# Splitting the first tokens batch by batch, keeping the residual on ScalarE alone, and making one mask per body

## The diff under test

Four things are changed. ScalarE and VectorE split batches 0 to 3 batch by batch (four chunks of 128 tokens in one instruction) in place of chunk by chunk, and the key and value projection of step s (s below 4) waits for its own batch alone. The adapter's mask of the second half (`mask_down(1)`) moves ahead of the low parts of batches 1 to 3. ScalarE copies all eight batches of the residual to acc, four before it squares the first queries and four behind, where VectorE had copied the odd ones. VectorE makes one attention mask in each of the bodies -2 to 5, behind rotate_q, in place of two groups of four in body -2.

```diff
@@ -207,7 +207,7 @@
         up_done, x1_ready = sem("up_done"), sem("x1_ready")
         x1_hi, x1_lo, x1_lo_rest = sem("x1_hi"), sem("x1_lo"), sem("x1_lo_rest")
         resid_turned = sem("resid_turned")
-        resid_kept = [sem("resid_kept_act"), sem("resid_kept_dve")]
+        resid_kept = sem("resid_kept")
 
         w_hi_ready, w_lo_dve, w_lo_pool = sem("w_hi_ready"), sem("w_lo_dve"), sem("w_lo_pool")
 
@@ -359,6 +359,8 @@
                     pe.wait_ge(acc_done, (s - 4).count(1, 1))
                 else:
                     pe.wait_ge(q_squared, (s - 1).count(1, 1))
+                if s.at < NB // 2:
+                    pe.wait_ge(x1_lo, s.at + 1)
                 if s.at == NB // 2 - 1:
                     pe.wait_ge(x1_lo_rest, CH)
                 if s.batch == 0:
@@ -457,19 +459,17 @@
                 for b in range(NB):
                     pe.wait_ge(x1_ready, CH * (b // 4 + 1))
                     if b >= 2:
-                        pe.wait_ge(resid_kept[b % 2], b // 2)
+                        pe.wait_ge(resid_kept, b - 1)
                     for c in range(CH):
                         last = nc.tensor.transpose(turn_ps[:, b % 2, c * P:(c + 1) * P], xt[:, c, b * P:(b + 1) * P], ident)
                     last.then_inc(resid_turned, 1)
-                for kept in resid_kept:
-                    pe.wait_ge(kept, NB // 2)
+                pe.wait_ge(resid_kept, NB)
 
             pe.wait_ge(lora_b_loaded, 16)
             lora_down(0)
             pe.wait_ge(lora_a_loaded, 16)
             lora_up(0)
             lora_down(1)
-            pe.wait_ge(x1_lo, CH)
 
             def body(i):
                 before, after, ahead = i - 1, i + 1, i + 2
@@ -588,6 +588,12 @@
             nc.scalar.preload_act_table_set("natural_log_exp_and_others")
 
             def split_input(t):
+                if t == 0:
+                    act.wait_ge(x1_ready, CH)
+                    for b in range(NB // 2):
+                        rows = slice(b * P, (b + 1) * P)
+                        nc.scalar.activation(xt_hi[:, :, rows], xt[:, :, rows], ACT.Copy).then_inc(x1_hi, 1)
+                    return
                 for c in range(CH):
                     act.wait_ge(x1_ready, t * CH + c + 1)
                     cols = slice(t * 512, (t + 1) * 512)
@@ -597,7 +603,7 @@
 
                 for b in batches:
                     act.wait_ge(resid_turned, b + 1)
-                    nc.scalar.activation(acc[:, b, :], turn_ps[:, 0, :], ACT.Copy).then_inc(resid_kept[0], 1)
+                    nc.scalar.activation(acc[:, b, :], turn_ps[:, b % 2, :], ACT.Copy).then_inc(resid_kept, 1)
 
             for piece in range(KV_PIECES):
                 split_weights(0, piece, None)
@@ -625,7 +631,7 @@
                 if i.at == -2:
                     split_input(1)
                     act.wait_ge(rope_ready, 1)
-                    keep_residual((0, 2))
+                    keep_residual(range(0, NB // 2))
                 if in_used:
                     split_weights(i.group + 1, 0, i + 2)
                     split_weights(i.group + 1, 1, i + 2)
@@ -643,7 +649,7 @@
                 if ahead.real:
                     use_q(ahead)
                 if i.at == -2:
-                    keep_residual((4, 6))
+                    keep_residual(range(NB // 2, NB))
                 if after.real:
                     exponentials(after, 2)
                 if i.real:
@@ -834,12 +840,13 @@
                 sum_input(0, c)
             for piece in range(KV_PIECES):
                 lo_weights(nc.vector, w_lo_dve, 0, piece)
-            for c in range(CH):
-                dve.wait_ge(x1_hi, c + 1)
-                cols = slice(0, TOK // 2)
-                nc.vector.tensor_tensor(xt_lo[:, c, cols], xt[:, c, cols], xt_hi[:, c, cols].bitcast(F32),
+            for b in range(NB // 2):
+                dve.wait_ge(x1_hi, b + 1)
+                rows = slice(b * P, (b + 1) * P)
+                nc.vector.tensor_tensor(xt_lo[:, :, rows], xt[:, :, rows], xt_hi[:, :, rows].bitcast(F32),
                                         ALU.subtract).then_inc(x1_lo, 1)
-            mask_down(1)
+                if b == 0:
+                    mask_down(1)
             for piece in range(KV_PIECES, IN_PIECES):
                 if piece not in POOL_PIECES:
                     lo_weights(nc.vector, w_lo_dve, 0, piece)
@@ -861,7 +868,7 @@
                 if ahead.real:
                     turn_blocks(ahead)
                 if i.at == -1:
-                    dve.wait_ge(mask_ready, 3)
+                    dve.wait_ge(mask_ready, 2)
                     dve.wait_ge(x1_lo_rest, CH)
                     dve.wait_ge(resid_turned, NB)
                 if in_used_before:
@@ -881,17 +888,12 @@
                     invert_sum(after, 1)
                 if in_used:
                     lo_weights(nc.vector, w_lo_dve, i.group + 1, 0)
-                if i.at == -2:
-                    mask_keys(range(0, NB // 2))
                 if i.real:
                     lo_probs(i, 2)
                 if ahead.real:
                     rotate_q(ahead)
-                if i.at == -2:
-
-                    for b in range(1, NB, 2):
-                        dve.wait_ge(resid_turned, b + 1)
-                        nc.vector.tensor_copy(acc[:, b, :], turn_ps[:, 1, :]).then_inc(resid_kept[1], 1)
+                if i.at + 2 < NB:
+                    mask_keys(range(i.at + 2, i.at + 3))
                 if i.real:
                     lo_probs(i, 3)
                 if after.real:
@@ -899,8 +901,6 @@
                     mask_scores(after, 3)
                 if ahead.real:
                     newton(ahead, slice(0, REP), q_guessed, q_newton, q_scale_ready)
-                if i.at == -2:
-                    mask_keys(range(NB // 2, NB))
                 if after.real:
                     invert_sum(after, 2)
                 if i.real:
```

## The program it belongs to

```python
def _L0_cond_ref(x, A, B, adapter_ids):
    Bx = jnp.einsum('bni,bri->bnr', x, B[adapter_ids])
    return jnp.einsum('bnr,bor->bno', Bx, A[adapter_ids]) * SCALING     # SCALING = 1.0

def _L1_cond_ref(x, Wq, Wk, Wv, Wo, q_norm_w, k_norm_w, k_cache, v_cache, block_table, cache_seqlens):
    q, k, v = ...                        # x against Wq, Wk, Wv
    q = _rope(_rmsnorm(q, q_norm_w), pos)
    k = _rope(_rmsnorm(k, k_norm_w), pos)
    kc, vc = ...                         # 512 cached rows of each batch, gathered by block_table
    valid = ...                          # cached keys below cache_seqlens, and all 128 new ones
    scores = jnp.einsum('bqhd,bkhd->bhqk', q, k_all) * SCALE
    scores = jnp.where(valid[:, None, None, :], scores, -1e+30)
    o = jnp.einsum('bhqk,bkhd->bqhd', jax.nn.softmax(scores, axis=-1), v_all)
    return jnp.einsum('bse,de->bsd', o.reshape(bsz, seqlen, HQ * D), Wo)

x = x + _L0_cond_ref(x, L0_cond_A, L0_cond_B, itok_B_3_7)
x = x + _L1_cond_ref(x, ...)
```

## Baseline

| | before |
|---|---|
| time, median of 3 runs | 1141.56 us (1140.98 to 1142.79) |
| the profiled execution: its own time, its span | 1141.41 us, 1139.6 us |
| PE, PEld, DVE busy | 1103.6 us (97%), 964.2 us (85%), 912.2 us (80%) |
| ACT, POOL busy | 758.0 us (67%), 739.8 us (65%) |
| the chain that ended last | PE 93%, DVE 2%, ACT 1%, DMA 1%, issue 1% |
| 20 to 30 us: PE busy, granted clock | 2.94 of 10 us, 0.70 |
| 30 to 40 us: PE busy, granted clock | 8.67 of 10 us, 0.95 |
| 40 to 50 us: PE busy, granted clock | 6.17 of 10 us, 0.66 |
| 50 to 60 us: PE busy, granted clock | 6.94 of 10 us, 0.83 |
| 90 to 110 us: PE busy, granted clock | 20.00 of 20 us, 1.00 |

### Profiler output for the unedited kernel

How to read it: one execution, slowest core, us unless ns; L and a number is a source line. 1 busy time by engine, 2 the same in 40 slices (tenths; PEclk the granted TensorE clock), 3 DMA queues, 4 the chain that set the end, 5 groups by cost and what they waited for, 6 DMA issues and landing times.

```text
span 1139.6 us, 20496 instructions
## 1 busy us (share of the span) xinstructions
PE 1103.6 (97%) x6464; PEld 964.2 (85%) x6464; DVE 912.2 (80%) x2664; ACT 758.0 (67%) x2144; POOL 739.8 (65%) x845
## 2 busy tenths in 40 slices
PE   4789999999999999999999999999999999999997
PEld 2578888888888888888888888888888888888885
DVE  8778788877878878887888788787787878878784
ACT  3376676666767667666767667676676766676663
POOL 7675666665767567576676667666676756766651
PEclk9799999999999999999999999999999999999999
DMA  6224223233233323332232422424224322322220
GB/s 230 66 56 128 59 56 112 61 107 75 56 106 95 92 61 79 87 115 55 74 103 49 128 67 46 112 69 117 56 66 112 103 74 66 92 67 66 65 66 28
DMA packets 184588, 94.65 MB, mean 83 GB/s; under 512 B 138016, under 2 KB 171424, under 8 KB 182560
## 3 DMA queue, kind: packets, MB, share of 16 engines
q1 hardware_dynamic: 175264, 59.78, 20.7%
q0 software_dynamic: 9216, 33.56, 9.7%
HBM read 74.44 MB, written 18.87 MB: 82 GB/s over the span
## 4 chain that ended last, share of the span: by engine, by line
PE 93%; DVE 2%; ACT 1%; DMA 1%; issue 1%; POOL 0%; SPq 0%; POOLq 0%; DVEq 0%; ACTq 0%
PE score_ps L405 19%; PE proj_ps L339 13%; PE proj_ps L341 13%; PE proj_ps L340 13%; PE turn_ps L419 12%; PE o_ps L339 7%; PE o_ps L341 6%; PE o_ps L340 6%; PE turn_ps L394 2%; PE score_ps L385 1%; PE turn_ps L462 0%; DMA kv_raw<-kv,rows_now 0%; PE score_ps L451 0%; DVE pt_lo L726 0%; DMA key_rows<-kv_raw 0%
## 5 line engine op out<-in xcount | busy, mean ns | idle before, releaser
L983 POOL TENSOR_SCALAR probs<-probs,row_inv 128x640 f32<-128x640 f32 x256 | 208.1, 816 | 236.6 <-DVE row_inv L748 236.4
L564 ACT ACTIVATE probs<-probs,row_bias,inv_rms 128x640 f32<-128x640 f32 x256 | 235.3, 919 | 86.0 <-DVE row_bias L743 85.5
L559 ACT ACTIVATE pt_hi<-turn_ps 128x512 fp32r<-128x512 f32 x320 | 188.5, 590 | 155.1 <-PE turn_ps L419 155.1
L726 DVE TENSOR_TENSOR pt_lo<-turn_ps,pt_hi 128x512 fp32r<-128x512 f32 x320 | 216.6, 682 | 36.3 <-ACT pt_hi L559 31.9
L736 DVE CUSTOM_DVE_ANT_0 probs<-score_ps,mask 128x640 f32<-128x640 f32 x256 | 209.0, 816 | 9.0 <-PE score_ps L405 1.2
L339 PE MATMUL proj_ps<-wqkv_hi,xt_hi 128*128 128x256 f32 (+1 forms) x512 | 179.7, 351 | 7.1 <-DVE xt_lo L840 7.1
L419 PE MATMUL turn_ps<-const,probs 128*128 128x128 f32 x1280 | 181.5, 272 | 1.4 <-POOL probs L983 1.2
L341 PE MATMUL proj_ps<-wqkv_hi,xt_lo 128*128 128x256 f32 (+1 forms) x512 | 173.9, 340 | 0.0
L340 PE MATMUL proj_ps<-wqkv_lo,xt_hi 128*128 128x256 f32 (+1 forms) x512 | 172.3, 337 | 0.0
L419 PEld LDWEIGHTS turn_ps<-const,probs 128*128 128x128 f32 x1280 | 152.9, 140 | 20.4 <-POOL probs L983 1.4
L339 PE MATMUL o_ps<-pt_hi,v_hi 128*128 128x512 f32 x320 | 132.9, 415 | 6.4 <-DVE pt_lo L726 5.2
(11 more groups left out here) (108 smaller groups left out, 2342.2 us busy)
## 6 DMA issues: line engine op xcount, KB each, us to landing
key_rows<-kv_raw SPq DMA_DIRECT2D x64, 256.0 KB, 2.6
w_raw<-w_qkv SPq DMA_DIRECT2D x7, 1536.0 KB, 6.9
lora_bt<-key_rows SPq DMA_DIRECT2D x128, 64.0 KB, 2.5
down<-key_rows SPq DMA_DIRECT2D x128, 64.0 KB, 2.5
w_raw<-w_o SPq DMA_DIRECT2D x8, 1024.0 KB, 5.3
out<-acc SPq DMA_DIRECT2D x8, 256.0 KB, 2.2
probs<-x_t SPq DMA_DIRECT2D x2, 512.0 KB, 4.9
probs<-x_t SPq DMA_DIRECT2D x1, 1024.0 KB, 10.5
```

Of the source, the lines that this page charges most:

```text
L559: nc.scalar.activation(pt_hi[:, (s.at + k) % 2, :], turn_ps[:, k % 2, :], ACT.Copy).then_inc(p_hi, 1)
L564: nc.scalar.activation(row, row, ACT.Exp, bias=row_bias[:, s.slot, h:h + 1], scale=inv_rms[:, s.slot, h:h + 1], accum_out=row_sum[:, s.slo ...
L726: nc.vector.tensor_tensor(pt_lo[:, slot, :], turn_ps[:, k % 2, :], pt_hi[:, slot, :].bitcast(F32), ALU.subtract).then_inc(p_lo, 1)
L983: nc.gpsimd.tensor_scalar(row, row, row_inv[:, s.slot, h:h + 1], 1.0, ALU.mult, ALU.mult).then_inc(p_scaled, 1)
```

## Forecast, written ahead of the run

TensorE was taken as busy without a gap past 90 us, so savings at its waits between 20 and 54 us should last. Earlier first scores gave 7 us, less 0.5 for masks: 1141.6 - 6.5 = 1135.1 us, range 1131.0 to 1139.3.

## Timing with the edit

Change in run time: -0.8%.

The changed kernel took 1132.55 us (1132.35 to 1132.77, 4 runs) beside 1141.44 us for the kernel before in the same comparison: 8.9 us less, ratio 0.992 with a 95% interval of 0.9907 to 0.9932. The profiled execution has a span of 1130.6 us, 9.0 us less than before.

What follows compares the result with a forecast made beforehand.

Steps and rivals of the forecast that it cites:

- The step on the first projection: First projection's 7.1 us wait for four low parts: begins about 5 us earlier, 2 to 2.5 us of it carrying on.
- The step on the residual: TensorE's turning, 3.9 us wait for VectorE's first residual copy: residual ends 1.5 to 6 us earlier, first projection's gain included.
- The step on the second group of masks: Masks (3.00 us) between the queries' high and low parts, TensorE waiting 3.1 us: leave the path, saving about 2.5 us.
- the two last steps: Residual ending 1.5 to 6 us earlier, and second mask group off the path to the queries' low part, about 2.5 us.
- the sum: First scores start at 45.3 to 51 us in place of 54.0: 7 us taken, less 0.5 us for masks.
- The charge for the later masks: Single masks in later bodies, 0.75 us each at most, where VectorE has slack: 0.5 us charged in all.
- The rival outcome: Early projection leaves TensorE idle, queries' projection and turning at half clock, masks delay seven bodies' scores: 1144 us; slower 0.03.

## Review

### Why the prediction was right, and where its sum was off

The kernel became 8.9 us faster (1141.44 to 1132.55 us). The prediction was 1135.1 us, 6.5 us faster, with a range of 1131.0 to 1139.3 us: direction and range held, and the gain was undersized by 2.4 us.

**The main cause** is VectorE's order of work in the first bodies. Four masks stood in its queue ahead of the rotation of the first queries and of the first residual copy, for which TensorE waited 3.9 us; the four copies and four more masks stood ahead of the queries' low part, for which it waited 3.1 us. With the residual on ScalarE and the masks moved, but the tokens split as before, the kernel was 7.9 us faster; the split by batches alone was 1.4 us faster (0.1 to 2.3), and its profile shows 0.4 us.

**The step on the first projection was mis-sized.** It said that TensorE would begin about 5 us earlier and that 2 to 2.5 us of it would carry on. It began 4.4 us earlier (27.6 to 23.2 us), and nothing that shows carried on: the queries' projection of step 0 (the first pair of key head and batch) ended at 37.3 us, 37.2 before, with inputs that came about 0.5 us later in this execution. VectorE wrote the same four low parts; its sums of the second half, without the wait of 1.4 us ahead of them, did begin 1.5 us earlier (31.67 to 30.16 us). But TensorE ran out of work behind its early start and waited 4.3 us for those sums, and then the granted clock was 0.50 from 32 to 35 us, where it was 1.00 before: most of the adapter's last four matmuls and the first ones of that projection ran at half clock (0.43 us apart for 512 columns, where 0.23 is full clock). By these rows, that took back what VectorE had won. Even an earlier end would have met a second barrier: the rotation began only at 38.7 us, behind three operations of VectorE on one element a partition, of 1.2 us each.

**The step on the residual held.** It was to end 1.5 to 6 us earlier, near 42.5 us at full and near 47 us at half clock; it ended at 44.4 us, 4.3 us earlier. ScalarE's copy takes 0.60 us as before, and TensorE no longer waits 3.9 us for VectorE's first one. Part of the 4.3 us is clock: two batches were turned and copied every 1.96 us before, at a granted clock of 0.50 from 42 to 47 us, and every 1.4 us after, at 1.00. It took the masks' move as well: with the copies alone moved the residual ended 1.1 us earlier, with the masks alone moved 3.8 us, because ScalarE squares the queries between its fourth and fifth copy and the masks had held the rotation ahead of that (it begins at 40.9 us before and at 38.7 us after). The forecast had counted the first projection's 2 to 2.5 us into this step, and they did not come.

**The step on the second group of masks held**, at 3.1 us in place of about 2.5: TensorE's wait of 3.1 us for the queries' low part is gone. But the two last steps do not fall to one part of the change each. With the residual alone on ScalarE (4.5 us faster) this wait went too, since VectorE then made the masks 5 us earlier, in its idle time; with the masks alone moved (4.6 us faster) it came back, since VectorE was still copying when it should have made even the one mask. 4.5 and 4.6 make more than the 7.9 us of both together, but their intervals (3.1 to 5.9 and 3.0 to 6.9 us) are too wide to read anything from that.

**What the sum left out is the clock behind the first scores.** The scores began at 46.6 us, 7.4 us earlier (4.3 and 3.1), which is close to the 7 us that the sum took. That is in part luck: those 7 us were to hold 2 to 2.5 us of the first projection, which gave nothing, while the wait for the low part gave 3.1 us and the residual 4.3 us without it. (51 us as the latest start of the scores doesn't follow from the terms either: 54.0 less 1.5 and 2.5 us is 50.0.) The sum stopped at the scores. From the scores to the end of the next queries' projection before took 6.4 us (54.0 to 60.4) and after 4.8 us (46.6 to 51.4): TensorE had waited 3.1 us ahead of the scores, and from 55 to 58 us the granted clock was 0.50. All three kernels with a wait of 3.0 or 3.1 us there fell to half clock within a microsecond of its end (with the split alone and with the masks alone too); none of the others fell behind the start of the scores. The chain before:

```profile
56.97 0.43 PE proj_ps L339
57.39 0.43 PE proj_ps L340
57.82 0.43 PE proj_ps L341
58.24 0.28 PE proj_ps L339
```

and the chain after:

```profile
48.65 0.23 PE proj_ps L339
48.88 0.23 PE proj_ps L340
49.11 0.23 PE proj_ps L341
49.34 0.23 PE proj_ps L339
```

The same matmuls of 512 columns are 0.43 us apart in the one, half clock (1.2 GHz), and 0.23 us in the other, full clock (2.4 GHz). With the scores ahead of them (2.94 us before, 2.01 us after) that makes the 1.6 us, and 7.4 + 1.6 = 9.0 us is the difference of the spans. The Trainium skill, "TensorE: Matmul & The Clock Gate", section "The HAM clock gate", says that the throttled state is the default and that activity releases it. The traces agree: in the kernel without the split TensorE waited 7.1 us, from 20.6 to 27.7 us, and the granted clock was 0.50 from 25 to 31 us; with six matmuls put into that gap, whose results nothing reads, it stayed at 1.00 until 28 us.

What the split gives on top of the other two parts, 1.5 us by the spans and 1.0 us by the measured times, whose intervals overlap, is clock for the most part: without it the key and value projection of step 1, behind the last residual copy, took 2.6 us at half clock, with it 1.5 us, although it starts no earlier. The six matmuls in the gap, without the split, had the same effect (1.5 us; 9.3 us faster than before, where without them it was 7.9 us). How work at 21 to 26 us decides the clock at 45 us is open: in between the kernels with and without it did the same for 10 us, and the one with it ran half a microsecond later.

**The charge for the later masks was too high.** 0.5 us was set for single masks in the bodies that follow; from the end of the queries' projection of step 1 to the end of the span both kernels need 1079.2 us, so they cost nothing that shows. One mask took 0.48 us at the median. Nor did spreading them win anything: with all eight in one group behind the first rotation the kernel was 8.85 us faster, as with one in each body.

The rival outcome, a start so thin in work that everything behind it runs at half clock, did occur in part (0.83 granted between 30 and 40 us, 0.95 before), but the turning ran at full clock (1.00 between 40 and 50 us), and the slow stretch lay ahead of the residual, where the projection's end of 37.3 us was not the last thing the rotation waited for.

### What to carry to other kernels

In the first bodies of a pipelined kernel, look in each engine's queue for work without a near deadline (masks, copies for later) that stands ahead of an operation for which the busiest engine waits, and move it behind; here it did not have to be spread, only to stand behind. Ask of each wait what holds its engine there: the wait of 3.1 us for the low part behind the masks went when the residual copies left VectorE and every mask stayed ahead of it, and remained when only the masks moved. Beginning the bottleneck engine earlier can be worth next to nothing when the engine that feeds it has the same work in the same order. And a gap can cost more than its length: behind the 3.1 us the same work took 1.6 us longer, at half clock.

### What the runs showed of the hardware

VectorE's small operations with two SBUF inputs stretched beside GpSimd out of proportion to their size. In the changed kernel `guess * guess` on 128x1 took 1.26 us at 35.0 us, beside GpSimd's subtractions for xt_lo (1.25 us each), and on 128x4 it took 0.15 us at 42.3 us with GpSimd idle. The Trainium skill, "SBUF — State Buffer", section "Who interferes with whom", says that a VectorE operation with two SBUF inputs contends with a GpSimd operation that reads SBUF, and that the port pair they share is an exclusive lock. The trace agrees: three such small operations in a row lasted 1.26, 1.21 and 1.19 us, as long as one subtraction of GpSimd.

The four copies that make the key order, each from SBUF to SBUF, took 0.9 us in all in the kernel before, 1.90 us in the changed one, beside GpSimd's sum for the rotation, and 3.53 us with the masks alone moved, beside its subtractions for the key and value parts; that GpSimd is the reason was not tested. And the same split of tokens, with the same instructions and the same waits up to there, left the adapter's last four matmuls at 2.83 us in the changed kernel and at 3.78 us in the one with all masks in one group, where everything ran 0.5 us later: the granted clock was 0.50 from 32 to 35 us in the one and from 30 to 36 us in the other. What decides that was not followed.
